# Moving routing, gate transposes, a root and the Gram matrix between the steps of a feed-forward pipeline

**Profiler page.** One profiled execution on the slowest core, in us unless ns is written; L12 is line 12 of the kernel. 1 busy time (PEld: TensorE's weight loads), 2 busy tenths in 40 slices (PEclk: granted clock), 3 DMA queues, 4 the chain that ended last, 5 costly groups with the idle time before them and its releaser, 6 DMA issues.

```text
span 1088.8 us, 21671 instructions
## 1 busy us (share of the span) xinstructions
PE 1001.9 (92%) x8016; PEld 515.6 (47%) x8016; DVE 959.6 (88%) x1186; ACT 890.0 (82%) x1466; POOL 485.9 (45%) x893
## 2 busy tenths in 40 slices
PE   6389999999999999999999999999899999999998
PEld 3022222222222222222222236787677777777876
DVE  7799999999999999999999947798866988787665
ACT  5179999999999999999999987777775787678765
POOL 3363555455555544564556467342413431323331
PEclk9579999999999999999999999999999999999999
DMA  8911110111011101100110008575757466757763
GB/s 277 304 30 50 52 51 4 50 51 51 4 51 51 37 17 51 51 26 28 52 51 22 3 8 192 144 187 131 173 150 179 136 160 179 194 145 182 197 190 90
DMA packets 80473, 108.91 MB, mean 100 GB/s; under 512 B 23536, under 2 KB 33520, under 8 KB 80368
## 3 DMA queue, kind: packets, MB, share of 16 engines
q1 hardware_dynamic: 66336, 100.98, 34.4%
q10 hardware_dynamic: 14032, 6.55, 2.3%
HBM read 95.57 MB, written 11.93 MB: 99 GB/s over the span
## 4 chain that ended last, share of the span: by engine, by line
DVE 54%; PE 27%; ACT 7%; issue 6%; DMA 5%; POOL 1%; SPq 1%; ACTq 0%; DVEq 0%; POOLq 0%
DVE NEGMAX L1065 46%; PE PS L1456 7%; PE PS L1458 7%; PE PS L1457 7%; PE PS L1358 2%; DVE HF L1106 2%; DVE HL L1114 2%; ACT PR L858 2%; DMA GATE<-gate_d 1%; PE PS L1331 1%; ACT PS L955 1%; ACT HH L948 1%; ACT L955 1%; DVE ln_st L1000 1%; DMA shift_d<-SHT 1%
## 5 line engine op out<-in xcount | busy, mean ns | idle before, releaser
L1065 DVE TENSOR_REDUCE NEGMAX<-PS 128x1 f32<-128x1024 f32 x512 | 584.6, 1208 | 10.4 <-PE PS L1294 9.7
L858 ACT ACTIVATE PR<-PS 128x512 f32<-128x512 f32 x1024 | 538.9, 600 | 37.1 <-PE PS L1331 24.2
L1358 PE MATMUL PS<-PR,VG 128*32 128x256 f32 (+1 forms) x3840 | 321.3, 406 | 17.3 <-ACT PR L858 2.0
L1331 PE MATMUL PS<-QB,KB 32*128 32x512 bf16 x1024 | 260.1, 387 | 3.7 <-DMA QB<-shift_d 2.5
L1294 PE MATMUL PS<-KA,QA 32*128 32x512 bf16 x1024 | 204.3, 397 | 31.2 <-DVE NEGMAX L1065 22.4
L1106 DVE TENSOR_TENSOR HF<-PS,GATE 128x1024 f32<-128x1024 f32 x128 | 156.2, 1221 | 72.7 <-ACT PS L955 62.3
L1331 PEld LDWEIGHTS PS<-QB,KB 32*128 32x128 bf16 x1024 | 75.0, 91 | 239.8 <-ACT PR L858 137.4
L955 ACT ACTIVATE PS<-PS 128x1024 f32<-128x1024 f32 x128 | 129.2, 1010 | 71.5 <-PE PS L1458 70.9
L948 ACT ACTIVATE HH<-HF 128x1024 fp32r<-128x1024 f32 (+1 forms) x136 | 139.8, 1029 | 34.4 <-DVE HF L1106 32.6
L770 POOL TENSOR_TENSOR HL<-HF,HH 128x1024 fp32r<-128x1024 f32 (+1 forms) x32 | 69.2, 2162 | 165.8 <-ACT HH L948 165.8
L1358 PEld LDWEIGHTS PS<-PR,VG 128*32 128x32 f32 x3840 | 76.4, 108 | 130.7 <-issue 64.6
(11 more groups left out here) (186 smaller groups left out, 970.1 us busy)
## 6 DMA issues: line engine op xcount, KB each, us to landing
GATE<-gate_d SPq DMA_DIRECT2D x256, 256.0 KB, 4.1
QA<-q_stack SPq DMA_DIRECT2D x64, 128.0 KB, 2.6
QB<-q_stack SPq DMA_DIRECT2D x16, 256.0 KB, 2.9
KB<-k_stack SPq DMA_DIRECT2D x16, 256.0 KB, 3.0
KA<-k_stack SPq DMA_DIRECT2D x60, 64.0 KB, 2.4
q_stack<-PARTS SPq DMA_DIRECT2D x12, 256.0 KB, 4.4
k_stack<-PARTS SPq DMA_DIRECT2D x12, 256.0 KB, 4.6
RAWU<-in_L_ffn_W_up_dram ACTq DMA_DIRECT2D x4, 512.0 KB, 13.0
```

The costliest lines, as they stand in the source:

```text
L858: nc.scalar.activation(PR[:, s % PRING, r, :], PS[:, SCORE_BANK[n], :], ACT.Exp, scale=SCALE_A).then_inc(p_ready, 1)
L1065: nc.vector.tensor_reduce(NEGMAX[:, hs % 2, col:col + 1], PS[:, e:e + 2, :].rearrange("p b n -> p (b n)"), axis=AX_X, op=ALU.max, negate=T ...
L1331: mm(PS[:, SCORE_BANK[n], :], KB[strip, u, mt * P:(mt + 1) * P], QB[strip, u, half * BANK:(half + 1) * BANK], start=True, stop=True).then_ ...
L1358: last = mm(PS[STRIP * r:STRIP * (r + 1), 7, cols], VG[:, u, mt, r // 2, :], PR[:, s % PRING, r, cols], start=mt == 0, stop=mt == TB - 1 a ...
```

**Starting point.**

| | before |
|---|---|
| median of three runs | 1092.47 us |
| profiled execution: its own time | 1090.65 us |
| its span | 1088.8 us |
| PE busy | 1001.9 us (92%) |
| DVE busy | 959.6 us (88%) |
| ACT busy | 890.0 us (82%) |
| POOL busy | 485.9 us (45%) |

**Reference program.**

```python
x = x + attn_a(layernorm(x))      # 16 heads, two softmaxes per head, rms norm of each head's output
x = x + ffn(layernorm(x))
x = x + attn_b(layernorm(x))      # energy = einsum('nahd,nbhd->nab', q, k): one 16x16 matrix a batch
x = x + ffn(layernorm(x))

# ffn, E = 64 experts, F = 64, top 8
shared = silu(xf @ Ws_up) @ Ws_down
aff = xf @ centroids.T
_, idx = top_k(aff + expert_biases, 8)
w = sigmoid(take_along_axis(aff, idx)); w = w / (sum(w) + 1e-8)
cw = zeros((T, E)).at[arange(T)[:, None], idx].add(w)
h = silu(einsum('td,edf->etf', xf, W_up))
y = einsum('etf,efd->etd', h, W_down)
out = shared + einsum('etd,te->td', y, cw)
```

**Modification.** Four things move. The `gate_T` that makes the gates of chunks 1, 2, 4 and 6 goes from step 15 of the chunk ahead to its step 16. The fourth chunk's `x_T`, `affinity`, `top` and `sum` go from steps 1, 4, 6, 7 of chunk 2 to steps 0, 1, 3, 4, with its `gate_T` staying at step 8. The Gram matrix and the items behind it up to the softmax go one step sooner, ahead of the transpose of the same chunk, and the Gram matmul gets a wait for the norm of its own. On GpSimd the norm of the last heads (`heads_norm`, eleven instructions) runs behind the items of step (0, 4), among them the root for the norm of chunk 1, and no longer before step (0, 0). `low_on_pool` reads `SIDE`, so some `low` splits change engines.

```diff
-    (0, 14): [("heads", 1)], (0, 15): [("gate_T", 1)],
+    (0, 14): [("heads", 1)], (0, 16): [("gate_T", 1)],
...
-    (1, 13): [("sum", 2)], (1, 14): [("norm", ("f", 3))], (1, 15): [("gate_T", 2)],
-    (2, 1): [("x_T", ("f", 3))], (2, 4): [("affinity", 3)], (2, 6): [("top", 3)], (2, 7): [("sum", 3)], (2, 8): [("gate_T", 3)],
+    (1, 13): [("sum", 2)], (1, 14): [("norm", ("f", 3))], (1, 16): [("gate_T", 2)],
+    (2, 0): [("x_T", ("f", 3))], (2, 1): [("affinity", 3)], (2, 3): [("top", 3)], (2, 4): [("sum", 3)], (2, 8): [("gate_T", 3)],
...
-    also((n, 9), ("x_T", ("b", c)))
-    also((n, 10), ("gram", b))
-    also((n, 11), ("gram_k", b))
-    also((n, 12), ("q_k", b))
-    also((n, 13), ("energy", b))
-    also((n, 14), ("soft_exp", b), ("soft_mix", b))
+    also((n, 9), ("gram", b))
+    also((n, 10), ("gram_k", b))
+    also((n, 11), ("q_k", b))
+    also((n, 12), ("energy", b))
+    also((n, 13), ("soft_exp", b), ("x_T", ("b", c)), ("soft_mix", b))
...
-    also((n + 1, 15), ("gate_T", f))
+    also((n + 1, 16), ("gate_T", f))
...
             for k in (2 * NG - 2, 2 * NG - 1):
                 output(k)
-                heads_norm(k)
+                if k < 2 * NG - 1:
+                    heads_norm(k)
             for g in range(2 * NCH * WIDES):
                 n, w = divmod(g, WIDES)
                 side((n, w))
+                if (n, w) == (0, 4):
+                    heads_norm(2 * NG - 1)
...
                     elif stage == "gram":
+                        pe.wait_ge(ln_xn, LN["b", 2 * arg + 1] + 1)
```

**Effect.** New time over old: 1.0079, so slower.

The changed kernel takes 1100.11 us (median of 8 runs, 1095.93 to 1102.82) against 1090.64 us (8 runs) for the kernel before: a ratio of 1.0079, 95% interval 1.0057 to 1.0100. Between the medians it is 9.5 us slower. The profiled execution of the changed kernel took 1099.60 us, its span is 1097.8 us.

What follows compares the result with a forecast made beforehand. TensorE was taken to set the pace of the feed-forward stage, so only its waits could be won: 14.7 - 5.6 - 5 = 4 us won, from 1092.5 to 1088 us, range 1081 to 1094.

Steps and rivals of the forecast that it cites:

- the price of the later gates: Borders to four chunks: copy of CWT about 2 us later each; 5.6 us come back and 5 more are lost.
- The 3 us of slack: At the four chunk borders, about 3 of the 8 us of gate delay were to hide, leaving 5 lost.
- 1.7 us of clock: Behind the fourth chunk's 4.0 us gate-transpose wait, TensorE's clock averages 0.83 over 10 us; about 1.7 us come back.
- The wait of 5.6 us at the four transposes: Gate transposes other than the fourth chunk's wait 5.6 us for GpSimd; removed, but returned in waits for a later YS.
- The fourth chunk's routing: In chunk 2, routing starting three pairs sooner removes a 4.0 us gate-transpose wait; about 1.7 us of clock come back.
- The root and the Gram matrix: Transpose behind the late norm loses its 2.4 us wait if the root goes first; earlier Gram chain may win 1.0 us.
- The slower rival: Late gates bind fully at four borders (5.6 + 8 us), VectorE's lag costs 4, clock stays low: near 1097 us; slower 0.15.
- VectorE's lag: VectorE, nearly full in the second and fourth chunks, does not catch up for several pairs: 4 us more lost.

**Why the prediction was wrong.**

**The main cause.** The change is slower because four of the gate transposes stand one step later, so that the gates of chunks 1, 2, 4 and 6 reach VectorE 3 to 4 us too late, TensorE waits for what VectorE hands on, and its matmuls run at a lower clock behind these waits. The changed kernel takes 1100.1 us; with these transposes alone put back it takes 1087.8, and the kernel before with them alone moved goes from 1092.0 to 1105.0 us. (The kernel before took 1090.6 us beside the changed kernel and 1092.0 beside the others.) That it is the arrival of the gates, and not the place of the transposes and copies among TensorE's and ScalarE's work, is shown by a kernel in which the loads do not wait for the late store (they fetch the gates of the chunk before): 1085.6 us, with all compute work in the late order. That kernel is also spared the 5 us of waits for gates that the kernel before had. The prediction named this path but forecast a gain, 1092.5 to 1088 us; 1100.1 lies outside its range of 1081 to 1094.

**The step that failed: the price of the later gates.** The prediction put the delay of the copy to CWT at 2 us a chunk, let 3 of the 8 us hide in slack, and added the 5.6 us of removed waits: 10.6 us given back, of which 5.6 had been counted as won, so 5 us net. Measured, the net cost is 12.3 us (changed kernel against the one with the transposes put back) or 13.0 us (moved alone). Three parts of it were mis-sized or left out:

- The delay of a copy is 3.3 to 4.1 us, not 2. Against the kernel with the transposes put back, and counted from the `y_T` transposes ahead (from the first feed-forward matmul for chunk 1), the copies for chunks 1, 2, 4 and 6 start 4.1, 4.0, 3.3 and 3.3 us later, 14.6 us together where the prediction had 8. The expected 2 us hold for TensorE alone, which reaches the transposes 1.9, 1.7, 0.9 and 1.3 us later, as the wait ahead of them is gone. The copy also has a place in ScalarE's list. At the border to chunk 4 the transposes went from 869.82 to 870.83 us and the copy from 873.38 to 876.36, behind a table load, a SiLU and a copy of 3.3 us together that had followed it before.
- Nothing of it hid. At the four borders VectorE sits idle 4.2, 3.9, 3.9 and 3.7 us ahead of its first multiplication by gates. The 3 us of slack came from no row: in the kernel before, the first of these multiplications already starts 0.1 us after its gates land at all four borders.
- The clock had no term on the side of the loss. Over the four stretches between the sums of the chunks that hold these borders, the changed kernel takes 15.0 us more than the one with the transposes put back (2.6, 3.8, 4.7 and 3.9). Of these TensorE is idle for 9.5 (15.1 us of new waits, less the 5.6 removed), and for 5.5 it is busy longer with the same work; in three of the four its mean granted clock is 0.97, where it is 1.00 with the transposes put back. The prediction's sum counted 1.7 us of clock as won behind the one wait that it removed, and none as lost behind those that it made.

The path was also only half seen. The prediction followed it over ScalarE's copy YS to the next chunk's first down product, and that is where TensorE waits at chunks 1 and 2, for 1.6 and 3.4 us. At chunks 4 and 6 it takes another: the sum of the following chunk's routing stands directly behind the late multiplication in VectorE's list, GpSimd's product of gates waits for it, and TensorE's transpose at step 3 of the chunk waits 3.6 and 3.3 us, having waited for nothing before. The late gates made new waits of exactly the kind that the change was to remove: moved alone, they raise the transposes' waits from 9.6 us in five places to 12.0 in three.

**The wait of 5.6 us at the four transposes was not worth taking.** It is back in the kernel with the transposes put back (5.6 us in four places), and that kernel is 12.3 us faster. TensorE standing still there let the gates of the next chunk leave sooner, and that was worth more than it cost. The prediction did count these 5.6 us as returned, in a later wait for YS, so it had this sign right.

**The fourth chunk's routing: right mechanism, smaller size.** The prediction took 5.7 us for it, 4.0 of wait and 1.7 of clock. Moved alone it gave 3.8 us (1088.14 against 1091.97, interval of the ratio 0.9947 to 0.9983). In its trace the wait is gone and the stretch of chunk 2 that held it is 5.6 us shorter, but 2.2 us are lost at the start of chunk 2, where ScalarE now loads a table for the routing and one to go back ahead of YS, 1.28 us each in the traces. The Trainium skill, "ScalarE: Activation LUTs", section "What ACT_TABLE_LOAD costs", puts such a load at about 1283 ns; the trace agrees. The same section counts a drain of about 1380 ns to every switch; in the trace of the changed kernel none shows, as the load starts at 767.79 us and the next activation at 769.09. The two parts also meet: late gates alone lengthen the stretch that ends in chunk 2 by 2.9 us, the routing alone by 2.2, both by 6.0, as the chain of waits there goes through the gates first and then through both table loads, and a transpose of step (2, 0) waits 2.0 us for the late copy out of the bank that they share.

**The root and the Gram matrix: not worth what was put down.** The prediction took 2.4 and 1.0 us. The kernel that has the routing, the root and the Gram part takes 1087.82 us, the one with the routing alone 1088.14: 0.3 us between them, less than the runs of either spread (over 5 us). The Gram part was not run by itself, so what it does is bounded by this difference only. The wait of 2.4 us that the root was to remove is 2.2 and 1.5 us in two other kernels in which the root stands where it was, and 1.4, 1.3 and 1.5 us in three in which it was moved: by these about 1 us of it at most is the root's, and it never goes away. Of the softmax chain the wait for MIXT (0.50 us each time) is gone, but the one for MIX rose from 0.8 to 1.05 us.

**The slower rival.** The prediction's way to a slower kernel was that the late gates bind fully at all four borders, 5.6 and 8 us, and that VectorE's lag costs 4 us more; less the 5.6 us of waits removed that is 12 us net, where 12.3 to 13.0 were measured, and it gave 1097 us. The binding at all four borders is what came, and the prediction gave 0.15 to any loss of over 0.5%. That the sums agree so well is in part luck: the copies are 14.6 us later and not 8, and no run shows 4 us of VectorE's lag as such; what the traces show beyond the idle time is TensorE's slower matmuls.

**How it could have been read.** The chain of waits of the kernel before already went through the transfer of GATE at the start of chunk 4, and from 570 us on VectorE waited for GATE in five places (5.1 us). In its trace the second half of the first gates of chunks 1, 2, 4 and 6 lands at 708.60, 762.66, 880.93 and 989.40 us, and the multiplication by them starts at 708.68, 762.74, 881.06 and 989.48. So there was no slack to hide a later start in. From the copy out of PSUM the gates need a store of 2.24 us and a load of 4.07 us in the trace, more than one step. The Trainium skill, "DMA: Bandwidth & Descriptors", section "Rules for kernel authors", says to issue a DMA early, compute, and wait on its semaphore late; the kernel whose loads don't wait for the store shows what an early issue is worth here, 14.5 us against the changed kernel.

**What to carry to other kernels.**

When the busiest engine waits for an item, ask first what hangs on the item: if it feeds a transfer whose consumer already waits, moving it behind more work trades a short wait for a longer one elsewhere. To remove such a wait, move its inputs sooner (as the routing was, 3.8 us won) and not the item later (13.0 us lost). Follow a delayed operation down the list of every engine that works on it: TensorE's part came 1 to 2 us later here and ScalarE's 3 to 4, and what stands behind a late operation is as late as it is and may feed a third engine. And give a new wait of TensorE a term for the clock behind it: here 9.5 us of idle time came with 5.5 us of slower matmuls.

**What the runs showed of the hardware.**

The wait for the result of the second attention's DRAM round trip moves between otherwise like kernels: the load of RT took 4.6 us to land in the second batch before, 7.4 us with the gate transposes put back and 6.8 us with the routing moved alone, and TensorE waited 0, 2.8 and 2.3 us for it. TensorE's granted clock then fell to 0.94 of full speed over 925 to 955 us in the latter two, from 1.00 in the kernel before, and it was 0.72 over the ten microseconds in which TensorE waited 3.41 us at the start of chunk 2 of the changed kernel. Behind the wait of 3.62 us at the start of chunk 4 the matmuls took 0.43 us each, where they took 0.23 in the kernel before. So a wait may cost more than its length, and part of what one trace shows as a gain at one place is taken back at another by transfers that now meet differently. Why the load of RT took longer in these executions stays open.
